# An LSTM step's i and g products, sums and tanh ahead of those of f, with other fill on TensorE and GpSimd's long instructions in halves

## The chip, the cores and the metric

The kernel runs on one core of a Trainium2 chip, written by hand against the five engines: TensorE (PE in the profile, PEld for its weight loads), VectorE (DVE), ScalarE (ACT), GpSimd (POOL) and the DMA queues of SyncE (SP). Engines run their own instruction lists and wait for one another by semaphores. The metric is the device time of the whole program in microseconds.

## The reference

Input x is (8 batches, 512 steps, 256 features) and cond (8, 256). Four layers follow one another, each added to its input:

- L0: a full Haar wavelet transform and its inverse with a gate computed from cond. The gate multiplies every level, so it comes to x * (2 + gate).
- L1: a mixture of experts over each token: a shared SwiGLU (256 -> 512 -> 256) and 8 experts with GELU (256 -> 256 -> 256), of which two are weighted by a sigmoid router.
- L2: an LSTM over the 512 steps: `A = x_t Wx + h Wh + b`, split into i, f, o (sigmoid) and g (tanh), `c = f c + i g`, `h = o tanh(c)`.
- L3: a leaky scan over the 512 steps: `gate = sigmoid(h Wh' + z_t Wz' + b)`, `h = tanh(h * leak + gate * z_t)`.

Outputs are float32. Both recurrences have 512 steps that must follow one another.

## The kernel before, in words

Everything is pipelined by LSTM step s. The tokens are cut into 32 chunks of 16 steps (128 tokens, STEPS = 16). Chunk c has its own clock v = s - base(c); table `PIECES` says at which v each piece of TensorE work of a chunk is issued: `up` (a tile of the experts' or the shared layer's first product, two k halves of three matmuls each, 128 columns), `down` (three matmuls of 256 columns), `gate` (a tile of x Wx for 8 steps: a bias matmul and six of 64 columns, into the same PSUM tiles in which the recurrent products are added), `turn` and `router`. In each step these pieces fill TensorE while the recurrence is on other engines. `fill_pieces` sorts those of a step by ORDER (gate, up, down, first gate, turn, router). The scan of L3 runs 11 steps behind (LAG = 11) in the same loop.

All products are split: a float32 operand is a float16 high and low part and three products are added. So h is written twice: `h_both[..., 0]` (high, L792, semaphore hi_ready) and `h_both[..., 1]` (low, L805, lo_ready); s of the scan likewise (`s_both`, high by ScalarE at L482, low by VectorE at L761, s_lo_ready).

One step on each engine, in program order:

- TensorE (loop at the end of `build`): wait hi_ready; low weights times h for two f tiles (4 matmuls), for four i/g tiles (8); wait lo_ready; high weights for f (4, then f_done), for i and g (8, then ig_done); the scan's low weights (`scan_low`, 4) or, every eighth step, `scan_inputs(p, 0)` (7); the first fill piece (not in those eighth steps); wait f_summed, as o shares its PSUM tile with f; o's 8 matmuls (o_done); the scan's high weights (4, s_done); the rest of the fill. All go through `add` at L830, so all have line L830.
- VectorE: `early(s)` (pieces of the mixture); the sum of f from PSUM (L748, `gate_sums`); s's low part (L761); the sum of i and g (L748); `late(s)` (one instruction of 256 columns in nearly every step: `hid_lo` L672, `hid_hi`/`hid` L661, `glu_tmp` L654, `moe_sum`); `parts` (L771: the two products f c and i g at once); the sum of o (L748); c (L777); the scan's sum (L782); a step of the router; h high (L792), h (L794), the scan's link (L799), h low (L805).
- ScalarE: GELUs, s high and `s_hist` (L482, L483), copies to float16, one tanh over i, g and f (L510, 48 columns), z's copy (L516), tanh of o (L519), tanh of c (L522), the scan's tanh (L525).
- GpSimd: low parts of x1 (L407), x2 (L414), z (L420) and the sum for y (L426), each behind lo_ready of the step (`behind_h`); then the scan's `leaked` (L438) and `s_add` (L397).

Of the kernel before, what the change touches and what calls it, by code (L numbers as in the profile page):

```python
# [7 lines left out]
ALU = mybir.AluOpType  # L8
# [33 lines left out]
def base(c):  # L42
# [3 lines left out]

PIECES = {
# [20 lines left out]
    20: [("gate", 0, 0), ("gate", 0, 1), ("gate", 0, 2), ("gate", 0, 3)],  # L68
    21: [("gate", 0, 4), ("gate", 0, 5), ("gate", 0, 6)],
# [43 lines left out]
def build(nc, x, cond, vec_cols, L0_W1, L0_W2, router_W, router_b, w1, w3, w2, W1e, W2e,  # L113
          Wx, Wh, bias_rows, L3_W, out):
    with ExitStack() as ctx:
# [194 lines left out]
        def _(sp):  # L310
# [22 lines left out]
            for s in range(BEGIN, END + 1):  # L333
# [4 lines left out]
                if p is not None:  # L338
                    sp.wait_ge(y_ready, p + 1)
                    sp.dma_start(out[:, :, PTOK * p:PTOK * (p + 1)], y[:, p % 2].rearrange("p k t b -> p k (t b)"))\  # L340
                        .then_inc(y_stored[p % 2], 16)
# [4 lines left out]
        def _(pool):  # L346
# [45 lines left out]

            def add_leaked(scan):
# [5 lines left out]
            for s in range(BEGIN, END + 1):  # L399
# [3 lines left out]
                for c, v in live(s):  # L403
                    if v == X1_SPLIT_AT and c > 0:
                        pool.wait_ge(x1_high, c + 1)
                        behind_h(s)
                        pool.tensor_tensor(x1_p[1][:, c % 2], x1T[:, c % 3], x1_p[0][:, c % 2], ALU.subtract)\  # L407
                            .then_inc(x1_low, 1)
# [13 lines left out]
                if p is not None:  # L422
                    wait(pool, y_stored[p % 2], 16 * (p // 2))
                    pool.wait_ge(s_hist_ready, PART * (p + 1))
                    behind_h(s)
                    pool.tensor_tensor(y[:, p % 2].rearrange("p k t b -> p k (t b)"), z_of[p % 2],  # L426
                                       s_hist[:, p % 2].rearrange("p k t b -> p k (t b)"), ALU.add).then_inc(y_ready, 1)
# [14 lines left out]
        def _(act):  # L442
# [43 lines left out]
            for s in range(BEGIN, END + 1):  # L486
# [20 lines left out]
                if 0 <= s < T:  # L507
                    now, then = cell_gates[:, s % 2], cell_gates[:, (s + 1) % 2]
                    act.wait_ge(ig_summed, s + 1)
                    act.activation(now[:, 0:3 * HB], gate_sums[:, s % 2, 0:3 * HB], ACT.Tanh, scale=0.5 / SCALE)\  # L510
                       .then_inc(igf_act, 1)
# [17 lines left out]
        def _(dve):  # L529
# [144 lines left out]
            def early(s):  # L674
# [3 lines left out]
                if p is not None:  # L678
# [3 lines left out]
                    wait(dve, y_ready, p - 1)  # L682
# [4 lines left out]
                for c, v in live(s):  # L687
# [20 lines left out]
                    if v == X1_SPLIT_AT and c == 0:  # L708
                        dve.wait_ge(x1_high, 1)
                        dve.tensor_tensor(x1_p[1][:, 0], x1T[:, 0], x1_p[0][:, 0], ALU.subtract).then_inc(x1_low, 1)  # L710
# [40 lines left out]
            for s in range(BEGIN, END + 1):  # L751
                scan = s - LAG
                early(s)
                if 0 <= s < T:
                    half = s // PART % 2
                    now, then = cell_gates[:, s % 2], cell_gates[:, (s + 1) % 2]
                    dve.wait_ge(f_done, s + 1)
                    summed(slice(2 * HB, 3 * HB), fo_ps[half], slice(0, 2), s).then_inc(f_summed, 1)
# [50 lines left out]
        def _(pe):  # L809
# [27 lines left out]
            def gate_tile(c, half, n):  # L837
# [77 lines left out]
            def router(c):  # L915
                pe.wait_ge(x1_low, c + 1)
# [138 lines left out]
```

## Time and profile before

| | us |
|---|---|
| median of 3 runs | 1252.82 (1252.62 to 1253.14) |
| the profiled execution | 1253.34 |
| its span, first to last instruction | 1251.5 |
| PE / PEld busy | 1189.9 / 1098.4 |
| DVE / ACT / POOL busy | 1115.3 / 758.5 / 424.2 |

The granted clock of TensorE is 1.00 of full speed in each 100 us stretch from 100 to 1100 and 0.91 in that from 1100 to 1200. Busy time of TensorE counts each matmul until its modelled end, and matmuls overlap: starts may lie 0.025 us apart and each lasts 0.17. So a busy share near 100% leaves room for stretches in which no matmul starts. In the timelines a line stands for one instruction, or for several alike that follow one another (x4), from the start of the first to the end of the last.

### The profile page before, as it was taken

To read this page: it belongs to the slowest core of one execution; us is meant where nothing else is said; L and a number is where in the kernel's file an instruction comes from. 1 tells how busy PE (TensorE), PEld (TensorE's weight loads), DVE (VectorE), ACT (ScalarE), POOL (GpSimd) and SP (SyncE) were. 2 spreads that over 40 slices of the span, in tenths; PEclk is the share of its full clock that TensorE was granted. 3 is DMA by queue.
4 is the path that set the end of the run, shared out by engine and by line. 5 is a ranking of instruction groups with operands and counts; after the bars stand their busy time and mean duration, and the time that the engine had idled before them with its cause. 6 is when DMAs were issued, how large, how long until landed. Compare 5 with 4: busy or idle time off the path is not lost.

```text
span 1251.5 us, 78858 instructions
## 1 busy us (share of the span) xinstructions
PE 1189.9 (95%) x31764; PEld 1098.4 (88%) x31764; DVE 1115.3 (89%) x7280; ACT 758.5 (61%) x3844; POOL 424.2 (34%) x1302
## 2 busy tenths in 40 slices
PE   4799999999999999999999999999999999999973
PEld 4689999999999999999999999999999999999863
DVE  5889999999999999999999999999999999999764
ACT  3556666666666666666666666666666666666543
POOL 3113333333333333333333333333332333332222
PEclk8999999999999999999999999999999999999855
DMA  9000000000000000000000000000000000000000
GB/s 305 7 7 11 13 9 10 13 12 11 13 13 12 7 13 12 11 13 12 9 10 13 12 11 13 13 9 11 12 13 11 13 13 8 6 9 8 6 7 8
DMA packets 34622, 22.44 MB, mean 18 GB/s; under 512 B 19280, under 2 KB 33232, under 8 KB 34256
## 3 DMA queue, kind: packets, MB, share of 16 engines
q1 hardware_dynamic: 33024, 17.31, 4.9%
q8 instruction: 249, 4.08, 1.3%
q14 instruction: 117, 0.96, 0.2%
q10 hardware_dynamic: 1232, 0.10, 0.1%
HBM read 13.20 MB, written 4.19 MB: 14 GB/s over the span
## 4 chain that ended last, share of the span: by engine, by line
PE 80%; DVE 12%; ACT 4%; issue 3%; POOL 1%; DMA 0%; ACTq 0%; POOLq 0%; DVEq 0%
PE fo_ps L830 21%; PE ig_ps L830 18%; PE up_ps L830 18%; PE tok_ps L830 15%; PE scan_ps L830 8%; DVE gate_sums L748 3%; ACT cell_gates L519 2%; DVE moe_sum L647 1%; DVE parts L771 1%; ACT tanh_c L522 1%; DVE h_both L792 1%; DVE hid_hi L661 1%; DVE glu_tmp L654 1%; DVE s_both L761 1%; DVE h L794 1%
## 5 line engine op out<-in xcount | busy, mean ns | idle before, releaser
L830 PE MATMUL fo_ps<-h_both,Wh_lo 128*128 128x8 f16 x4096 | 257.1, 168 | 20.2 <-DVE h_both L792 14.9
L830 PEld LDWEIGHTS fo_ps<-h_both,Wh_lo 128*128 128x128 f16 x4096 | 183.7, 97 | 91.0 <-DVE h_both L792 68.1
L830 PE MATMUL fo_ps<-h_both,Wh_hi 128*128 128x16 f16 x4096 | 250.7, 169 | 0.6
L438 POOL TENSOR_TENSOR leaked<-s_hist,leak 128x16 f32<-128x16 f32 x511 | 112.8, 221 | 395.3 <-ACT s_hist L483 395.3
L510 ACT ACTIVATE cell_gates<-gate_sums 128x48 f32<-128x48 f32 x512 | 124.4, 243 | 178.3 <-DVE gate_sums L748 177.8
L748 DVE TENSOR_REDUCE gate_sums<-fo_ps 128x16 f32<-128x32 f32 x1024 | 192.4, 188 | 36.9 <-PE fo_ps L830 31.1
L519 ACT ACTIVATE cell_gates<-gate_sums 128x16 f32<-128x16 f32 x512 | 110.4, 216 | 164.4 <-DVE gate_sums L748 162.4
L830 PE MATMUL up_ps<-x_hi,W1e_hi 128*128 128x128 f16 x1024 | 191.6, 219 | 2.8 <-DVE hid_hi L661 2.1
L830 PE MATMUL up_ps<-x_lo,W1e_hi 128*128 128x128 f16 x1024 | 191.9, 219 | 0.0
L830 PE MATMUL up_ps<-x_hi,W1e_lo 128*128 128x128 f16 x1024 | 191.7, 219 | 0.0
L482 ACT ACTIVATE s_both<-s_links 128x16 f16<-128x16 f32 x511 | 117.7, 230 | 106.0 <-DVE s_links L799 93.3
L830 PEld LDWEIGHTS fo_ps<-h_both,Wh_hi 128*128 128x128 f16 x4096 | 175.1, 96 | 1.9 <-DVE h_both L805 0.9
L830 PE MATMUL ig_ps<-h_both,Wh_hi 128*128 128x16 f16 x4096 | 176.4, 169 | 0.0
L830 PE MATMUL ig_ps<-h_both,Wh_lo 128*128 128x8 f16 x4096 | 174.9, 166 | 0.0
L397 POOL TENSOR_TENSOR s_add<-s_add,leaked 128x16 f32<-128x16 f32 x512 | 147.2, 288 | 74.4 <-POOL leaked L438 1.7
L830 PE MATMUL tok_ps<-W2e_hi,hid_hi 128*128 128x256 f16 x512 | 139.4, 272 | 4.3 <-DVE hid_lo L672 3.6
L830 PE MATMUL tok_ps<-W2e_lo,hid_hi 128*128 128x256 f16 x512 | 139.5, 272 | 0.0
L830 PE MATMUL tok_ps<-W2e_hi,hid_lo 128*128 128x256 f16 x512 | 139.5, 272 | 0.0
L830 PEld LDWEIGHTS ig_ps<-h_both,Wh_lo 128*128 128x128 f16 x4096 | 138.9, 96 | 0.0
L830 PEld LDWEIGHTS ig_ps<-h_both,Wh_hi 128*128 128x128 f16 x4096 | 138.9, 96 | 0.0
L830 PE MATMUL scan_ps<-s_both,leakW_lo 128*128 128x8 f16 x2048 | 124.2, 166 | 11.0 <-ACT s_both L482 11.0
L672 DVE TENSOR_TENSOR hid_lo<-hid,hid_hi 128x256 f16<-128x256 f32 x320 | 132.6, 415 | 0.0
(164 smaller groups left out, 4521.1 us busy)
## 6 DMA issues: line engine op xcount, KB each, us to landing
x_in<-x_dram SPq DMA_DIRECT2D x32, 128.0 KB, 2.9
out_dram<-y SPq DMA_DIRECT2D x64, 64.0 KB, 2.0
W1e_sb<-W1e_dram SPq DMA_DIRECT2D x4, 512.0 KB, 9.2
W2e_sb<-W2e_dram SPq DMA_DIRECT2D x4, 512.0 KB, 8.9
w_sb<-w_dram SPq DMA_DIRECT2D x3, 512.0 KB, 7.9
Wx_sb<-Wx_dram SPq DMA_DIRECT2D x1, 1024.0 KB, 10.0
Wh_sb<-Wh_dram SPq DMA_DIRECT2D x1, 1024.0 KB, 11.2
gateW<-L_W_dram SPq DMA_DIRECT2D x2, 256.0 KB, 3.4
```

Of the source, the lines that this page charges most:

```text
L397: pool.tensor_tensor(add[:, :, :, 1], add[:, :, :, 0], leaked[:, :, :], ALU.add).then_inc(add_ready, 1)
L438: pool.tensor_tensor(leaked[:, :, :], was, leak[:, :, :], ALU.mult).then_inc(leaked_ready, 1)
L482: act.activation(s_both[:, (scan + 1) % 2, :, 0, :], s_pre, ACT.Tanh, scale=0.5).then_inc(s_hi_ready, 1)
L510: act.activation(now[:, 0:3 * HB], gate_sums[:, s % 2, 0:3 * HB], ACT.Tanh, scale=0.5 / SCALE)\
L519: act.activation(now[:, 4 * HB:5 * HB], gate_sums[:, s % 2, 3 * HB:4 * HB], ACT.Tanh, scale=0.5 / SCALE)
L522: act.activation(tanh_c[:, :], then[:, 3 * HB:4 * HB], ACT.Tanh, scale=0.5).then_inc(tanh_done, 1)
L647: ins = dve.scalar_tensor_tensor(out=moe_sum[:, :], in0=got, scalar=combine[:, c % 2, q - SHARED:q - SHARED + 1], in1=moe_sum[:, :], op0=A ...
L654: dve.scalar_tensor_tensor(out=glu_tmp[:, q, :], in0=gate_tanh[:, q, :], scalar=1.0, in1=up_ps[q][:, 0:2, :].rearrange("p a n -> p (a n)") ...
L661: return dve.scalar_tensor_tensor(out=to[:, (UNITS * c + q) % 3], in0=glu_tmp[:, q, :], scalar=0.5 / SCALE ** 2, in1=up_ps[q][:, 2:4, :].r ...
L672: dve.tensor_tensor(hid_p[1][:, r], hid[:, r], hid_p[0][:, r], ALU.subtract).then_inc(hid_ready, 1)
L748: return dve.tensor_reduce(gate_sums[:, s % 2, to].rearrange("p (j b) -> p j b", b=B), ps[:, :, tiles, at:at + B].rearrange("p a j b -> p ...
L830: return mm(to, w, a, start=start, stop=True, skip_group_check=True)
```

## The change

Four edits. (1) Order of i, g and f: on TensorE the i/g products go ahead of those of f, in the low and in the high part; on VectorE s's low part comes first, then the sum of i and g, then that of f; on ScalarE one tanh over 48 columns becomes one over i and g (32) and one over f (16), igf_act after the second. (2) `ahead_of_o`: where the first fill piece is a gate tile and the next a whole `up`, the first half of the `up` also goes ahead of o; in the steps with the scan's inputs the first piece now goes ahead of o as well. (3) The first two matmuls of gate tile 4 move from v = 21 to v = 20. (4) On GpSimd the low part of x1 and the sum for y are done in two halves, over k; the second half waits for s_lo_ready (`behind_s_lo`) in the same step. The counts of x1_low and y_ready double.

```diff
-    20: [("gate", 0, 0), ("gate", 0, 1), ("gate", 0, 2), ("gate", 0, 3)],
-    21: [("gate", 0, 4), ("gate", 0, 5), ("gate", 0, 6)],
+    20: [("gate", 0, 0), ("gate", 0, 1), ("gate", 0, 2), ("gate", 0, 3), ("gate", 0, 4, 0, 2)],
+    21: [("gate", 0, 4, 2, 7), ("gate", 0, 5), ("gate", 0, 6)],
...
@@ gpsimd
+            def behind_s_lo(scan):
+                if 0 <= scan < T - 1:
+                    pool.wait_ge(s_lo_ready, scan + 2)
...
                     if v == X1_SPLIT_AT and c > 0:
                         pool.wait_ge(x1_high, c + 1)
-                        behind_h(s)
-                        pool.tensor_tensor(x1_p[1][:, c % 2], x1T[:, c % 3], x1_p[0][:, c % 2], ALU.subtract)\
-                            .then_inc(x1_low, 1)
+                        for k in range(KD):
+                            if k == 0:
+                                behind_h(s)
+                            else:
+                                behind_s_lo(scan)
+                            pool.tensor_tensor(x1_p[1][:, c % 2, k], x1T[:, c % 3, k], x1_p[0][:, c % 2, k],
+                                               ALU.subtract).then_inc(x1_low, 1)
...
                     pool.wait_ge(s_hist_ready, PART * (p + 1))
-                    behind_h(s)
-                    pool.tensor_tensor(y[:, p % 2].rearrange("p k t b -> p k (t b)"), z_of[p % 2],
-                                       s_hist[:, p % 2].rearrange("p k t b -> p k (t b)"), ALU.add).then_inc(y_ready, 1)
+                    for k in range(KD):
+                        if k == 0:
+                            behind_h(s)
+                        else:
+                            behind_s_lo(scan)
+                        pool.tensor_tensor(y[:, p % 2, k].rearrange("p t b -> p (t b)"), z_of[p % 2][:, k],
+                                           s_hist[:, p % 2, k].rearrange("p t b -> p (t b)"), ALU.add)\
+                            .then_inc(y_ready, 1)
...
@@ scalar
-                    act.activation(now[:, 0:3 * HB], gate_sums[:, s % 2, 0:3 * HB], ACT.Tanh, scale=0.5 / SCALE)\
-                       .then_inc(igf_act, 1)
+                    act.activation(now[:, 0:2 * HB], gate_sums[:, s % 2, 0:2 * HB], ACT.Tanh, scale=0.5 / SCALE)
+                    act.wait_ge(f_summed, s + 1)
+                    act.activation(now[:, 2 * HB:3 * HB], gate_sums[:, s % 2, 2 * HB:3 * HB], ACT.Tanh,
+                                   scale=0.5 / SCALE).then_inc(igf_act, 1)
...
@@ vector
-                if 0 <= s < T:
-                    half = s // PART % 2
-                    now, then = cell_gates[:, s % 2], cell_gates[:, (s + 1) % 2]
-                    dve.wait_ge(f_done, s + 1)
-                    summed(slice(2 * HB, 3 * HB), fo_ps[half], slice(0, 2), s).then_inc(f_summed, 1)
                 if 0 <= scan - 1 < T - 1:
                     dve.wait_ge(s_hist_ready, scan)
...
                 if 0 <= s < T:
+                    half = s // PART % 2
+                    now, then = cell_gates[:, s % 2], cell_gates[:, (s + 1) % 2]
                     dve.wait_ge(ig_done, s + 1)
                     summed(slice(0, 2 * HB), ig_ps[half], slice(0, 4), s).then_inc(ig_summed, 1)
+                    dve.wait_ge(f_done, s + 1)
+                    summed(slice(2 * HB, 3 * HB), fo_ps[half], slice(0, 2), s).then_inc(f_summed, 1)
                 late(s)
...
@@ tensor
+            def ahead_of_o(pieces, one):
+                ahead, rest = pieces[:1], pieces[1:]
+                if not one and ahead and ahead[0][2][0] == "gate" and rest and rest[0][2][0] == "up" and len(rest[0][2]) == 3:
+                    order, c, piece = rest[0]
+                    return ahead + [(order, c, piece + (0,))], [(order, c, piece + (1,))] + rest[1:]
+                return ahead, rest
...
                     pe.wait_ge(hi_ready, s + 1)
+                    for j in range(4):
+                        low_weights(ig_ps, j, IG_TILES[j])
                     for j in range(2):
                         low_weights(fo_ps, j, FO_TILES[j])
-                    for j in range(4):
-                        low_weights(ig_ps, j, IG_TILES[j])
                     pe.wait_ge(lo_ready, s + 1)
+                    for j in range(4):
+                        ins = high_weights(ig_ps, j, IG_TILES[j])
+                    ins.then_inc(ig_done, 1)
                     for j in range(2):
                         ins = high_weights(fo_ps, j, FO_TILES[j])
                     ins.then_inc(f_done, 1)
-                    for j in range(4):
-                        ins = high_weights(ig_ps, j, IG_TILES[j])
-                    ins.then_inc(ig_done, 1)
...
-                    if p is None:
-                        fill(pieces[:1])
-                        pieces = pieces[1:]
+                    ahead, pieces = ahead_of_o(pieces, p is not None)
+                    fill(ahead)
                     pe.wait_ge(f_summed, s + 1)
```

## Rows read from the trace of the kernel before

**Rows 1.** The page's part 4, shares of the chain that ended last, by engine.

```profile
PE 80%; DVE 12%; ACT 4%; issue 3%; POOL 1%; DMA 0%; ACTq 0%; POOLq 0%; DVEq 0%
```

**Rows 2.** List of waits: engine and line waiting, releaser, us in total, times, longest.

```profile
PEld fo_ps L830 <- DVE h_both L792: 68.1, 292, 1.0
```

**Rows 3.** Timeline of step 242: start us, us, engine, line, operation, out<-in [idle before <-releaser].

```profile
611.51 0.21 ACT L483 ACTIVATE s_hist<-s_links 128x16 f32<-128x16 f32 x1
...
611.78 0.19 DVE L748 TENSOR_REDUCE gate_sums<-fo_ps 128x16 f32<-128x32 f32 x1
...
611.81 0.22 POOL L438 TENSOR_TENSOR leaked<-s_hist,leak 128x16 f32<-128x16 f32 x1 [1.44 <-ACT s_hist L483]
...
611.88 0.17 DVE L761 TENSOR_TENSOR s_both<-s_hist,s_both 128x16 f16<-128x16 f32 x1
...
611.98 0.22 DVE L748 TENSOR_REDUCE gate_sums<-ig_ps 128x32 f32<-128x64 f32 x1
...
612.12 0.42 DVE L672 TENSOR_TENSOR hid_lo<-hid,hid_hi 128x256 f16<-128x256 f32 x1
...
612.24 0.24 ACT L510 ACTIVATE cell_gates<-gate_sums 128x48 f32<-128x48 f32 x1 [0.23 <-DVE gate_sums L748]
...
612.51 0.19 DVE L771 SCALAR_TENSOR_TENSOR parts<-cell_gates 128x32 f32<-128x32 f32 x1
...
612.62 0.18 DVE L748 TENSOR_REDUCE gate_sums<-fo_ps 128x16 f32<-128x32 f32 x1
...
612.84 0.22 ACT L519 ACTIVATE cell_gates<-gate_sums 128x16 f32<-128x16 f32 x1 [0.36 <-DVE gate_sums L748]
...
612.96 0.20 ACT L522 ACTIVATE tanh_c<-cell_gates 128x16 f32<-128x16 f32 x1
```

**Rows 4.** Timeline of step 242, TensorE: first matmuls of the step, of o, of the next.

```profile
611.18 0.26 PE L830 MATMUL fo_ps<-h_both,Wh_lo 128*128 128x8 f16 x4
...
612.09 0.24 PE L830 MATMUL fo_ps<-h_both,Wh_lo 128*128 128x8 f16 x4
...
613.43 0.26 PE L830 MATMUL fo_ps<-h_both,Wh_lo 128*128 128x8 f16 x4
```

**Rows 5.** Timeline of step 243: the sum of f, and o's first matmuls.

```profile
614.02 0.19 DVE L748 TENSOR_REDUCE gate_sums<-fo_ps 128x16 f32<-128x32 f32 x1 [0.36 <-PE fo_ps L830]
...
614.27 0.26 PE L830 MATMUL fo_ps<-h_both,Wh_lo 128*128 128x8 f16 x4
```

**Rows 6.** Timelines of steps 247 and 249: GpSimd's long instruction and L761.

```profile
622.90 0.52 POOL L426 TENSOR_TENSOR y<-s_add,s_hist 128x128 f32<-128x128 f32 x1 [1.21 <-DVE h_both L805]
...
623.20 0.25 DVE L761 TENSOR_TENSOR s_both<-s_hist,s_both 128x16 f16<-128x16 f32 x1
...
627.43 0.48 POOL L420 TENSOR_TENSOR z_lo<-s_add,z_hi 128x128 f16<-128x128 f32 x1 [1.41 <-DVE h_both L805]
...
627.75 0.19 DVE L761 TENSOR_TENSOR s_both<-s_hist,s_both 128x16 f16<-128x16 f32 x1
```

**Rows 7.** Timeline of VectorE in a step with y's sum under way.

```profile
841.92 0.60 DVE L672 TENSOR_TENSOR hid_lo<-hid,hid_hi 128x256 f16<-128x256 f32 x1
```

**Rows 8.** Timelines of TensorE: steps 252 and 254, first matmuls, o's, the next step's.

```profile
633.99 0.26 PE L830 MATMUL fo_ps<-h_both,Wh_lo 128*128 128x8 f16 x4
...
634.87 0.25 PE L830 MATMUL fo_ps<-h_both,Wh_lo 128*128 128x8 f16 x4
...
638.48 0.26 PE L830 MATMUL fo_ps<-h_both,Wh_lo 128*128 128x8 f16 x4
...
639.40 0.25 PE L830 MATMUL fo_ps<-h_both,Wh_lo 128*128 128x8 f16 x4
...
640.77 0.24 PE L830 MATMUL fo_ps<-h_both,Wh_lo 128*128 128x8 f16 x4
```

**Rows 9.** Timelines of the scan's last steps, VectorE and GpSimd.

```profile
1235.24 0.17 DVE L761 TENSOR_TENSOR s_both<-s_hist,s_both 128x16 f16<-128x16 f32 x1 [0.41 <-ACT s_hist L483]
1235.29 0.22 POOL L438 TENSOR_TENSOR leaked<-s_hist,leak 128x16 f32<-128x16 f32 x1 [1.08 <-ACT s_hist L483]
```

More of the change, by code:

```diff
@@ L338, in _ @@
                 if p is not None:
-                    sp.wait_ge(y_ready, p + 1)
+                    sp.wait_ge(y_ready, KD * (p + 1))
                     sp.dma_start(out[:, :, PTOK * p:PTOK * (p + 1)], y[:, p % 2].rearrange("p k t b -> p k (t b)"))\
@@ L681, in early @@
                     dve.wait_ge(x2_ready, 2 * c + half + 1)
-                    wait(dve, y_ready, p - 1)
+                    wait(dve, y_ready, KD * (p - 1))
                     dve.scalar_tensor_tensor(
@@ L709, in early @@
                         dve.wait_ge(x1_high, 1)
-                        dve.tensor_tensor(x1_p[1][:, 0], x1T[:, 0], x1_p[0][:, 0], ALU.subtract).then_inc(x1_low, 1)
+                        dve.tensor_tensor(x1_p[1][:, 0], x1T[:, 0], x1_p[0][:, 0], ALU.subtract).then_inc(x1_low, KD)
                     for q in HID_EARLY_AT:
@@ L835, in add_split, with gate_tile @@
                 return add(to, W[0], a[1])
-            def gate_tile(c, half, n):
+            def gate_tile(c, half, n, first=0, end=7):
                 which, j = TILES[n]
@@ L847, in gate_tile @@
                     pe.wait_ge(x2_low, 2 * c + half + 1)
-                add(to, bias_parts[:, :], pick_tok[:, tile], start=(j == 0))
-                for k in range(KD):
-                    ins = add_split(to, [w[:, k, cols] for w in Wx_p], [a[:, k, toks] for a in x2_p])
+                if first == 0:
+                    add(to, bias_parts[:, :], pick_tok[:, tile], start=(j == 0))
+                products = [(k, w_part, a_part) for k in range(KD) for w_part, a_part in ((0, 0), (1, 0), (0, 1))]
+                for k, w_part, a_part in products[max(first - 1, 0):end - 1]:
+                    ins = add(to, Wx_p[w_part][:, k, cols], x2_p[a_part][:, k, toks])
                 if half == 1 and n == len(TILES) - 1:
@@ L870, in up @@
                     if q == 0:
-                        pe.wait_ge(x1_low, c + 1)
+                        pe.wait_ge(x1_low, KD * (c + 1))
                         wait(pe, gelu_done, E * c - 1)
@@ L915, in router @@
             def router(c):
-                pe.wait_ge(x1_low, c + 1)
+                pe.wait_ge(x1_low, KD * (c + 1))
                 if c == 0:
@@ L960, in _ @@
                     pe.wait_ge(hi_ready, s + 1)
+                    for j in range(4):
+                        low_weights(ig_ps, j, IG_TILES[j])
                     for j in range(2):
                         low_weights(fo_ps, j, FO_TILES[j])
+                    pe.wait_ge(lo_ready, s + 1)
                     for j in range(4):
-                        low_weights(ig_ps, j, IG_TILES[j])
-                    pe.wait_ge(lo_ready, s + 1)
+                        ins = high_weights(ig_ps, j, IG_TILES[j])
+                    ins.then_inc(ig_done, 1)
                     for j in range(2):
```

## The prediction

> **What bounds the kernel now.** I read the chain of waits first: 80% of it is TensorE, 12% VectorE [rows 1]. That looks like a kernel bound by TensorE, but the list of waits says how: 292 times TensorE's weight loads stand idle until VectorE has written the new h (68.1 us) [rows 2]. So in most steps TensorE's queue runs dry just before h arrives, and the LSTM's own loop sets the step. The timeline of a plain step (number 242) shows the loop. Count from its first matmul, 611.18, to that of the next step, 613.43: 2.25 us [rows 4]. The sum of f starts at +0.60, the low part of s (L761) at +0.70, the sum of i and g at +0.80, one tanh over i, g and f at +1.06, `parts` at +1.33, the sum of o at +1.44; tanh of o, tanh of c and h follow in a fixed train, 0.81 us from the start of o's sum to the next step [rows 3, 4]. The o products start at +0.91 and so are ready before the sum of o wants them.
>
> I write m for the step modulo 16; a chunk of 16 steps repeats. By the same timelines the steps of a chunk last 2.24 to 2.27 us except m = 3 (2.33), 7 (2.31), 11 (2.44), 14 (2.29) and 15 (2.30), 36.4 us in all. TensorE idles 1.06 us of that; nothing of TensorE's work is removed, so this is all that any change of order can win, 30 times: 33 us.
>
> **Distances that the sum uses**, all from rows: a recurrent matmul every 0.025 us (eight of them lie between the sums of f and of i, g) [rows 3]; a VectorE sum starts 0.04 after the products' end; the sum of i, g holds VectorE for 0.14 (611.98 to 612.12), that of f for 0.10; a ScalarE tanh of 16 columns holds the engine 0.12 (612.84 to 612.96) and ends 0.22 after its start, one of 48 columns ends 0.24 after it; 0.035 from VectorE's end to ScalarE's start and back [rows 3]. TensorE waits for the sum of f before it touches o's columns; where that wait is the last one (step 243), o's first matmul comes 0.06 after the end of the sum: 614.02 + 0.19 = 614.21, then 614.27 [rows 5]. From that matmul o's sum can start at the earliest 0.39 later (eight matmuls, one drain of 0.17, 0.04, and 0.01 where the queue had stood).
>
> **i and g ahead of f, in a plain step.** Products of i, g are ready 4 matmuls (0.10) earlier, so their sum starts at +0.70. L761 now comes first: `s_hist` ends at +0.54 (611.51 + 0.21) and L761 starts at +0.58, done in time. The sum of f has its products at +0.80 but VectorE only at 0.70 + 0.135 = +0.83; it ends at +1.02 (it ended at +0.79). The tanh of i, g starts at 0.70 + 0.22 + 0.035 = +0.96; f's own tanh waits for ScalarE, and one of 32 columns I take at 0.135, the 0.12 of 16 columns and about 0.01 for the next 16 (48 columns end 0.02 later than 16): +1.09, end +1.31. `parts` can start at +1.34, where it was +1.33. Nothing is won here: what i and g gain, f's second instruction takes back, and the 0.42 us VectorE instruction in between (now from +0.94) ends at about +1.33 anyway.
> The price is at o. Its wait ends at 1.02 + 0.06 = +1.075, where o started at +0.91. The half `up` piece put ahead (three matmuls of 0.056) fills TensorE until +1.08, so TensorE loses nothing, but o's sum starts at 1.08 + 0.39 = +1.47 instead of +1.44: **+0.03 per plain step** (m = 0, 2, 5, 6, 8; m = 4 as well, less 0.01). Bounds: if the sum of f follows that of i, g after 0.11 (as another sum does), 0.00; if ScalarE holds 0.15 and f's sum starts 0.02 later, +0.05.
>
> **Where no fill covers the wait.** `ahead_of_o` adds the half piece only if the first piece is a gate and the second a whole `up`. m = 9 and 12 have half an `up` alone: TensorE is through at +0.88 (633.99 to 634.87) [rows 8], waits to +1.075 (0.19), and had only 0.06 to 0.07 idle at the step's end. m = 12: +0.13. m = 14 has the rest of a gate tile (5 matmuls, through at +0.86 where o started at 639.40, +0.92 [rows 8]) and has no idle at all: 638.48 to 640.77 is 2.29 of matmuls. Two matmuls move to m = 13 (-0.06). m = 3: both the 7 inputs of the scan and the gate tile lie ahead, until +1.01; idle 0.06 where it was 0.03, and the step is full: +0.03.
>
> **GpSimd against L761.** y runs from 622.90 to 623.42 and L761, started at 623.20, takes 0.25 and ends 0.03 after it; beside z's low part (627.43, 0.48) it takes 0.19, again to 0.03 after [rows 6], and beside x1's low part (0.67, m = 11) 0.38 by the same pattern. Alone it takes 0.17. So L761 ends 0.03 after the end of a GpSimd instruction that runs when it starts. Moved to +0.58 it meets them earlier: they start at +0.38, after h's low part, and z_lo takes 0.48 (to +0.86), x2's low part 0.43 or 0.48. The sum of i, g starts 0.08 before L761's end: at +0.82 with z_lo, no earlier than now, and f's sum follows at +0.95, to +1.14. o starts at +1.19, its sum at +1.59: **+0.15** in m = 1. In m = 9 TensorE stalls 1.19 - 0.88 = 0.31 less its 0.07: **+0.24**. m = 13: the step before ran late by TensorE, which brings GpSimd 0.10 ahead: +0.03. m = 14: x2_lo to +0.81, L761 to +0.84, f's sum ends at +1.08, o at +1.14: stall 0.28, less the two matmuls' 0.06: **+0.22**. m = 10 follows a step that TensorE ends 0.10 late, so its x1 copy on ScalarE is out of the way: +0.02.
> What the halves win: x1's first half (I estimate 0.43, the time of x2's low part, which has as many columns) ends at +0.81, L761 at +0.84, the sum of i, g starts at +0.76 against +1.00, and o's sum at +1.53 against +1.63: m = 11 **-0.10**. y's half I estimate at 0.35, between leaked's 0.22 for 16 columns and the whole 0.52 for 128: it is gone by +0.73 and L761 costs nothing. But its second half waits for L761 and starts about 0.08 after it, +0.84 to +1.19, and there runs into `hid_lo`. One late `hid_lo`, at 841.92, started while a y had 0.30 left and took 0.60 [rows 7] instead of 0.42 [rows 3]: it lost what y had left beyond its own first 0.12. `hid_lo` from +0.94 with 0.25 left loses 0.12: `parts` at +1.45, o's sum at +1.56 against +1.50: m = 7 **+0.05**. m = 15 comes after the late m = 14, so the second half is nearly through: **-0.04**.
> The page "SBUF — State Buffer" of the Trainium skill (Who interferes with whom) says that an instruction of VectorE with two SBUF inputs and a GpSimd instruction that reads SBUF exclude each other for the whole instruction, whoever starts first. It would spare the second half of x1, whose neighbour `hid_hi` reads one input from PSUM; row and rule agree on `hid_lo`.
>
> **The sum.** Per chunk: plain 5 x 0.03 and m = 4: 0.03 -> 0.18; m = 1: 0.13 to 0.15, 3: 0.03, 7: 0.05, 9: 0.24, 10: 0.02, 11: -0.10, 12: 0.13, 13: 0.03, 14: 0.22, 15: -0.04. Together 0.9 us, 2.5% of 36.4. Times 30.5 chunks (512 steps less the last, which have no fill): 27.5 us. In the last 21 steps, at the lower of the two clock levels for a good part, o starts from f's sum too: 0.03 to 0.12 each, 1.5 us. The profiled execution took 1253.34 us (span 1251.5), 0.5 above the median of 1252.82: 1253.3 + 29 = 1282.3, as a median **1282 us**. Lower end of this case: 0.00 in plain steps and z_lo's steps at half price, 1266; upper end: 0.05 in plain steps and all TensorE stalls longer by 0.03, 1298.
>
> **Rivals.**
> *The halves win and the rest is covered: faster, 1244.* If f's sum ended by +0.99, o's sum would stay behind `parts` at +1.44, where it is; the stalls of m = 9, 12, 14 would have to vanish in the 1.06 us idle; then L761 free of y and x1 gives 0.19 + 0.06 + 0.05 = 0.30 us a chunk, 9 us. It decides at one point, the start of f's sum: at +0.83 it loses, at +0.80, when its products are ready, it wins. For it: o had 0.14 us of slack. Against it: f's sum is queued behind the longest sum on VectorE, and m = 14 has no idle. 0.13.
> *Gain and loss cancel: 1253.* The same gain against stalls only in the three uncovered steps. 0.04.
> *The lock goes to GpSimd in every step: 1310.* L761 now starts at +0.58, and GpSimd's `leaked` at +0.63 (611.81). If `leaked` held L761 until +0.85, its sum would be no earlier than now in all steps and f's end 0.1 later: 0.1 more in some nine steps a chunk, 28 us. Against it: in the last steps of the scan L761 starts at 1235.24, `leaked` at 1235.29, the same distance, and L761 takes 0.17 [rows 9]. 0.05. The rule of the Trainium skill's page "SBUF — State Buffer" (Who interferes with whom), the first to start blocks the other, would give L761 the pair here; by it, this row agrees.
> Something else slower, such as a lower granted clock with TensorE idle more: 0.02.
>
> **The numbers.** Forecast 0.76, with its own range 1266 to 1298; rivals as said. A time within 0.2% (2.5 us) is what a measurement can't tell from no change. Slower 0.83, same 0.04, faster 0.13. The range 1250 to 1300 leaves out most of the faster case and the 1310 one.
>
> **What would show it.** Right: in a plain step the sum of f starts about 0.13 after that of i, g and not when its products are ready; o's sum starts 0.39 after o's first matmul and no longer 0.11 after `parts`; TensorE's waits for the sum of f, of which the list of waits now has next to nothing, grow to some 20 us; L761 takes over 0.25 us beside z_lo and x2_lo and 0.17 beside y; `hid_lo` takes over 0.5 in m = 7. Wrong: `parts` clearly before +1.30, or o's sum still right behind it.

## The result and the profile after

The changed kernel takes 1291.1 us (median of 4 runs, 1289.3 to 1292.2) where the kernel before, on the same chip, takes 1252.7 (1252.3 to 1253.1): a ratio of 1.030, with a 95% interval of 1.0288 to 1.0312. It is 38.4 us slower, at the same mean granted clock (0.967, before 0.968). The forecast was 1282, range 1250 to 1300.

Three lines of the changed kernel's page: span, busy time by engine, and the chain that ended last.

```profile
span 1288.7 us, 79466 instructions
...
PE 1221.7 (95%) x31764; PEld 1102.1 (86%) x31764; DVE 1140.5 (88%) x7280; ACT 806.7 (63%) x4356; POOL 457.1 (35%) x1397
...
PE 43%; DVE 43%; ACT 8%; issue 4%; POOL 1%; DMA 0%; ACTq 0%; POOLq 0%; DVEq 0%
```

VectorE had 12% of that chain before [rows 1] and has 43% now. The list of waits says which of its instructions TensorE waits for (engine and line waiting, releaser: us in total, times, longest):

```profile
PEld ig_ps L846 <- DVE h_both L808: 75.8, 330, 0.8
...
PEld fo_ps L846 <- DVE gate_sums L765: 35.7, 155, 1.0
...
PE fo_ps L846 <- DVE gate_sums L765: 3.7, 12, 0.8
```

The wait for h is where it was [rows 2]. New is the wait for the sum of f: 35.7 and 3.7 us, where the kernel before shows 2.2 and 1.6:

```profile
PEld fo_ps L830 <- DVE gate_sums L748: 2.2, 4, 1.0
...
PE fo_ps L830 <- DVE gate_sums L748: 1.6, 3, 0.9
```

A plain step, number 246, starts at 638.85. Its timeline without what lies beside the loop (start us, us, engine line op out<-in):

```profile
638.85 0.35 PE L846 MATMUL ig_ps<-h_both,Wh_lo 128*128 128x8 f16 x8
...
639.43 0.17 DVE L773 TENSOR_TENSOR s_both<-s_hist,s_both 128x16 f16<-128x16 f32 x1
...
639.55 0.23 DVE L765 TENSOR_REDUCE gate_sums<-ig_ps 128x32 f32<-128x64 f32 x1
...
639.69 0.18 DVE L765 TENSOR_REDUCE gate_sums<-fo_ps 128x16 f32<-128x32 f32 x1
...
639.79 0.41 DVE L689 TENSOR_TENSOR hid_lo<-hid,hid_hi 128x256 f16<-128x256 f32 x1
639.80 0.23 ACT L525 ACTIVATE cell_gates<-gate_sums 128x32 f32<-128x32 f32 x1
...
639.93 0.25 PE L846 MATMUL fo_ps<-h_both,Wh_lo 128*128 128x8 f16 x4
639.94 0.20 ACT L527 ACTIVATE cell_gates<-gate_sums 128x16 f32<-128x16 f32 x1
...
640.17 0.19 DVE L787 SCALAR_TENSOR_TENSOR parts<-cell_gates 128x32 f32<-128x32 f32 x1
...
640.32 0.19 DVE L765 TENSOR_REDUCE gate_sums<-fo_ps 128x16 f32<-128x32 f32 x1
```

Read it against [rows 3, 4]. The sum of i, g starts at +0.70 (it was +0.80), that of f at +0.84, 0.14 behind it; `parts` at +1.32, 0.01 earlier than before. So much for what the new order gives. TensorE touches o at +1.08 (it was +0.91), o's sum starts at +1.47, 0.39 later, and the step takes 2.285 us instead of 2.25. All 16 steps of a chunk, where m is the step's number modulo 16 (median lengths over the run, first matmul to first matmul, worked out from the traces; us):

```
m         0     1     2     3     4     5     6     7     8     9    10    11    12    13    14    15    sum
before  2.246 2.262 2.250 2.328 2.239 2.246 2.250 2.312 2.245 2.255 2.245 2.439 2.246 2.250 2.286 2.302 36.40
after   2.283 2.395 2.284 2.353 2.342 2.282 2.285 2.346 2.283 2.504 2.270 2.336 2.521 2.276 2.509 2.270 37.54
change  +.037 +.133 +.034 +.025 +.103 +.036 +.035 +.034 +.038 +.249 +.025 -.103 +.275 +.026 +.223 -.032 +1.14
forecast +.03 +.14  +.03  +.03  +.03  +.03  +.03  +.05  +.03  +.24  +.02  -.10  +.13  +.03  +.22  -.04  +0.90
```

The two profiled executions differ by 37.2 us. Of these 33.7 lie in steps 1 to 490 (1119.05 and 1152.76 us), where the forecast had 27.5; 1.5 in the last 21 steps (47.8 and 49.3), as forecast; 0.4 behind them; and 1.5 ahead of step 1. That step starts at 60.6 in the kernel before and at 62.1 in the changed one, but between 60.6 and 63.1 in the traces of all the kernels below, whatever their order, so this last part isn't shown to be the change's. Two steps carry most of the 0.24 that the forecast is short in a chunk: m = 12 with 0.15 and m = 4 with 0.07.

Both follow a step that turns z into the scan's inputs. Step 243 (m = 3) starts at 631.88, step 244 at 634.23. The timeline from the scan's sum on:

```profile
633.75 0.19 DVE L798 TENSOR_REDUCE s_sums<-scan_ps 128x16 f32<-128x32 f32 x1
...
633.92 0.16 DVE L613 MAX8 best<-biased 128x8 f32<-128x8 f32 x1
...
633.98 0.23 ACT L542 ACTIVATE s_turn<-s_sums 128x16 f32<-128x16 f32 x1
...
634.00 0.16 DVE L808 SCALAR_TENSOR_TENSOR h_both<-cell_gates,tanh_c 128x16 f16<-128x16 f32 x1
...
634.24 0.23 DVE L815 TENSOR_TENSOR_SCAN s_links<-s_turn,s_add 128x32 f32<-128x32 f32 x1
634.38 0.15 DVE L821 TENSOR_TENSOR h_both<-h,h_both 128x16 f16<-128x16 f32 x1
...
634.44 0.24 PE L846 MATMUL fo_ps<-h_both,Wh_lo 128*128 128x8 f16 x4
634.59 0.36 PE L846 MATMUL ig_ps<-h_both,Wh_hi 128*128 128x16 f16 x8
```

The scan's products stand behind o and behind the second half of its inputs in TensorE's queue. With o 0.23 later, the scan's sum L798 starts at +1.87, where in step 246 it starts at +1.66. The router's MAX8 (L613) is queued behind it and ahead of h, whose high part comes at +2.12 instead of +2.05; the scan's link L815 waits for `s_turn` on ScalarE and starts 0.01 into the next step, and the low part of h (L821) queues behind it: at +0.15 of step 244, not +0.08. TensorE's low weights are through with the matmuls of 634.44, and its high ones begin at 634.59, after L821. In m = 12 the same chain puts the low part of h at +0.22 and the sum of i, g at +0.83, and the step ends 0.15 later than forecast.

The other two steps that lose most, m = 9 and m = 14, went as forecast. Step 249 (m = 9) starts at 645.77. Its timeline with GpSimd's instruction, TensorE's last fill and o's first matmul:

```profile
646.15 0.48 POOL L430 TENSOR_TENSOR z_lo<-s_add,z_hi 128x128 f16<-128x128 f32 x1 [1.44 <-DVE h_both L821]
...
646.35 0.32 DVE L773 TENSOR_TENSOR s_both<-s_hist,s_both 128x16 f16<-128x16 f32 x1
...
646.59 0.21 DVE L765 TENSOR_REDUCE gate_sums<-ig_ps 128x32 f32<-128x64 f32 x1
...
646.59 0.22 PE L846 MATMUL up_ps<-x_lo,w_hi 128*128 128x128 f16 x1
...
646.72 0.17 DVE L765 TENSOR_REDUCE gate_sums<-fo_ps 128x16 f32<-128x32 f32 x1
...
646.95 0.26 PE L846 MATMUL fo_ps<-h_both,Wh_lo 128*128 128x8 f16 x4
```

`z_lo` ends at 646.63; L773, queued since +0.58, ends at 646.67 and took 0.32 (it was 0.19 [rows 6]). The sums follow, o starts at +1.18, and TensorE stood 0.31 us after its last fill (646.59 to 646.95, of which 0.056 is the matmul).

### The profile page after: what moved, and what is told of

The parts are those of the page before. It is cut to its first block, busy times and chain, and to the rows that moved or that the text cites. A ratio compares the mean times of both kernels' runs of the same rounds, so it can differ in the third digit from the quotient of the medians.

```text
span 1288.7 us, 79466 instructions
## 1 busy us (share of the span) xinstructions
PE 1221.7 (95%) x31764; PEld 1102.1 (86%) x31764; DVE 1140.5 (88%) x7280; ACT 806.7 (63%) x4356; POOL 457.1 (35%) x1397
## 4 chain that ended last, share of the span: by engine, by line
PE 43%; DVE 43%; ACT 8%; issue 4%; POOL 1%; DMA 0%; ACTq 0%; POOLq 0%; DVEq 0%
PE fo_ps L846 10%; PE ig_ps L846 10%; PE up_ps L846 9%; DVE gate_sums L765 9%; PE tok_ps L846 8%; PE scan_ps L846 6%; DVE moe_sum L664 5%; DVE s_both L773 4%; DVE hid_lo L689 4%; DVE h L810 3%; ACT cell_gates L536 3%; DVE parts L787 3%; DVE h_both L821 3%; DVE s_links L815 2%; ACT tanh_c L539 2%
## 5 line engine op out<-in xcount | busy, mean ns | idle before, releaser
L846 PE MATMUL fo_ps<-h_both,Wh_lo 128*128 128x8 f16 x4096 | 253.2, 168 | 12.3 <-DVE gate_sums L765 3.7
L453 POOL TENSOR_TENSOR leaked<-s_hist,leak 128x16 f32<-128x16 f32 x511 | 123.6, 242 | 384.6 <-ACT s_hist L498 384.5
L846 PEld LDWEIGHTS fo_ps<-h_both,Wh_lo 128*128 128x128 f16 x4096 | 173.3, 96 | 44.1 <-DVE gate_sums L765 35.7
L846 PE MATMUL up_ps<-x_hi,W1e_hi 128*128 128x128 f16 x1024 | 204.4, 219 | 2.4 <-DVE hid_hi L678 1.8
L846 PE MATMUL up_ps<-x_lo,W1e_hi 128*128 128x128 f16 x1024 | 204.5, 219 | 0.0
L846 PE MATMUL up_ps<-x_hi,W1e_lo 128*128 128x128 f16 x1024 | 204.3, 219 | 0.0
L525 ACT ACTIVATE cell_gates<-gate_sums 128x32 f32<-128x32 f32 x512 | 117.5, 229 | 136.7 <-DVE gate_sums L765 112.3
L846 PE MATMUL ig_ps<-h_both,Wh_lo 128*128 128x8 f16 x4096 | 181.2, 168 | 13.5 <-DVE h_both L808 13.3
L403 POOL TENSOR_TENSOR s_add<-s_add,leaked 128x16 f32<-128x16 f32 x512 | 151.9, 297 | 74.0 <-POOL leaked L453 1.3
L773 DVE TENSOR_TENSOR s_both<-s_hist,s_both 128x16 f16<-128x16 f32 x511 | 109.9, 215 | 32.7 <-ACT s_hist L498 30.7
```

The costliest lines, as they stand in the source:

```text
L403: pool.tensor_tensor(add[:, :, :, 1], add[:, :, :, 0], leaked[:, :, :], ALU.add).then_inc(add_ready, 1)
L453: pool.tensor_tensor(leaked[:, :, :], was, leak[:, :, :], ALU.mult).then_inc(leaked_ready, 1)
L525: act.activation(now[:, 0:2 * HB], gate_sums[:, s % 2, 0:2 * HB], ACT.Tanh, scale=0.5 / SCALE)
L773: dve.tensor_tensor(s_both[:, scan % 2, :, 1, :], s_hist[:, (scan - 1) // PART % 2, :, (scan - 1) % PART, :], s_both[:, scan % 2, :, 0, :] ...
L846: return mm(to, w, a, start=start, stop=True, skip_group_check=True)
```

## The experiments

Each kernel was timed beside the kernel before on its chip; ratios are to that. Short names: *halves* is GpSimd's part of the change, *fill* TensorE's half `up` piece ahead of o, *order* the rest.

**The parts alone.** The kernel before with the halves alone (a1), with the order alone (a2), with the fill alone (a3), and the changed kernel with f put back in front, which is halves and fill together (b4). The edits, cut to their core:

```
a1 (to the kernel before; y, and x1's low part likewise)
-  behind_h(s)
-  pool.tensor_tensor(y[:, p % 2], z_of[p % 2], s_hist[:, p % 2], ALU.add)
+  for k in range(KD):
+      behind_h(s) if k == 0 else behind_s_lo(scan)
+      pool.tensor_tensor(y[:, p % 2, k], z_of[p % 2][:, k], s_hist[:, p % 2, k], ALU.add)
a2 (to the kernel before)
-  tensor: f, then i, g      vector: sum f, s low, sum i g      scalar: tanh(i, g, f)
+  tensor: i, g, then f      vector: s low, sum i g, sum f      scalar: tanh(i, g), tanh(f)
a3 (to the kernel before)
-  if p is None: fill(pieces[:1]); pieces = pieces[1:]
+  ahead, pieces = ahead_of_o(pieces, p is not None); fill(ahead)
b4 (to the changed kernel)
-  the + line of a2
+  the - line of a2
```

> The kernel before with only GpSimd's two halves (x1's low part, the sum for y). Theory A (the loss is o's late start; the halves by themselves win): in m = 11 the sum of i and g comes 0.19 earlier, in m = 7 and 15 0.08 earlier where VectorE's hid_lo doesn't meet the second half; 0.2 to 0.3 us a chunk, so 1243 to 1247 us. Theory C (the second halves cost what the first ones win, by hid_lo or parts): 1251 to 1256 us.

> The kernel before with only the new order of i, g and f on TensorE, VectorE and ScalarE, no half up ahead of o, gate tile 4 whole, GpSimd's instructions whole. Theory A: TensorE stands from the end of its one piece (+0.91) to the end of f's sum (+1.075) in every plain step and in the scan's input steps from +0.81, so the steps become bound by TensorE: some 2.3 us a chunk more than before, 1320 to 1328 us. Theory B (the cost is in the path over the second tanh to parts and doesn't depend on the fill): no more than the changed kernel, 1285 to 1295 us.

> The kernel before with only the fill: half an up ahead of o, one piece ahead of o in the steps with the scan's inputs, gate tile 4 split. Theory A: o starts at +1.08 whatever the order of f, so its sum comes at +1.47 and plain steps lose the same 0.03; the scan's sum comes late in m = 3; m = 14 wins 0.04: 1256 to 1262 us. Theory B: no loss, as parts is untouched: 1251 to 1253 us.

> The changed kernel with f first again on all three engines, all else of the change kept (halves and fill). Theory A: the gain of the halves and the loss of a3 add up, 1247 to 1254 us; the order of i, g and f alone is then worth nearly all of the 38 us. Theory C: 1255 us or more.

Measured: a1 1253.35 us, 0.9994 (0.9985 to 1.0004). a2 1322.8, 1.055 (1.0526 to 1.0565). a3 1260.4, 1.0052 (1.0035 to 1.007). b4 1260.7, 1.0054 (1.0037 to 1.0071).

So the order costs about 31 of the 38 us beside halves and fill (1.030 less 1.0054), and 69 without the fill: in a2 the plain steps m = 0, 2, 5 and 6 last 2.37 to 2.38 (m = 8, which has more ahead of o, 2.27), and TensorE's loads wait for f's sum 234 times:

```profile
PEld fo_ps L831 <- DVE gate_sums L750: 60.7, 234, 1.1
```

The fill is needed by the order and costs 6 to 7 us alone. It moves o from +0.91 to +1.08 with f's sum where it was. Step 246 of a3, from 623.39, o's first matmul and o's sum:

```profile
624.47 0.25 PE L830 MATMUL fo_ps<-h_both,Wh_lo 128*128 128x8 f16 x4
...
624.86 0.19 DVE L748 TENSOR_REDUCE gate_sums<-fo_ps 128x16 f32<-128x32 f32 x1
```

o's sum starts at +1.47 and the step lasts 2.28: the whole 0.03 of such a step. m = 8 is another case: in the kernel before it already has a whole `up` ahead of o, which starts at +1.05 and not at +0.91. There the fill changes nothing (a3 +0.00) and the order alone costs the 0.03 (a2). The fill alone also costs 0.10 in m = 4, as much as the whole change does, and 0.04 in m = 15; m = 3 and m = 14 win 0.04 each.

The halves alone give nothing, and the theory that they win 6 to 10 us fell, here and in b4: m = 11 did fall by the expected 0.195 (2.439 to 2.245), but m = 7 rose by 0.02, m = 15 by 0.04 and m = 0 by 0.07. Step 247 (m = 7) of a1 starts at 624.17; VectorE and GpSimd:

```profile
624.58 0.35 POOL L438 TENSOR_TENSOR y<-s_add,s_hist 128x64 f32<-128x64 f32 x1 [1.21 <-DVE h_both L818]
...
624.97 0.23 DVE L761 TENSOR_REDUCE gate_sums<-ig_ps 128x32 f32<-128x64 f32 x1
...
625.11 0.41 DVE L685 TENSOR_TENSOR hid_lo<-hid,hid_hi 128x256 f16<-128x256 f32 x1
...
625.12 0.61 POOL L438 TENSOR_TENSOR y<-s_add,s_hist 128x64 f32<-128x64 f32 x1 [0.19 <-DVE s_both L774]
...
625.50 0.28 DVE L784 SCALAR_TENSOR_TENSOR parts<-cell_gates 128x32 f32<-128x32 f32 x1
```

The sum of i, g is on time (+0.80), so the first half costs nothing. The second starts 0.01 after `hid_lo`, is held by it and takes 0.61 where the first took 0.35; being late, it then holds `parts`, which takes 0.28 instead of 0.19, and o's sum starts at +1.53. In m = 15 it also delays what GpSimd does next (`s_add` and the power for the gates, 1.65 us long), so that `leaked` of m = 0 comes at +1.33 and holds `parts` there. The page "SBUF — State Buffer" of the Trainium skill (Who interferes with whom) has the later of two such instructions fully blocked while the first runs. The direction agrees; the size in these rows is smaller: after `hid_lo` ends at 625.52 y needs 0.21 more, not its whole 0.35.

**The tanh of f.** The changed kernel with one tanh over 48 columns that waits for both sums (a4), or for the sum of f alone, which VectorE makes after the other (a5):

```
-  act.wait_ge(ig_summed, s + 1)                                 (stays in a4)
-  act.activation(now[:, 0:2 * HB], ...)
   act.wait_ge(f_summed, s + 1)
-  act.activation(now[:, 2 * HB:3 * HB], ...).then_inc(igf_act, 1)
+  act.activation(now[:, 0:3 * HB], ...).then_inc(igf_act, 1)
```

> The changed kernel, but i, g and f under one tanh of 48 columns again, after the sum of f. Theory A (o's sum is what VectorE waits for, parts has 0.04 of room): parts stays at +1.32 to +1.34 and the time at 1289 to 1293 us. Theory B (the second ScalarE instruction is the cost): faster by 0.02 or more a step, 1280 us or less.

> The changed kernel with one tanh over i, g and f behind one wait, that for the sum of f. In a4 the second wait put the tanh at +1.115, 0.06 later than 0.035 after f's sum. If that second wait is all that a4 lost: tanh at +1.06, parts at +1.33, o's sum still at +1.47, the time that of the changed kernel within 3 us, 1288 to 1293 us. If one tanh is itself slower on this path: 1300 us.

Measured: a4 1301.4 us, 1.038 (1.0362 to 1.0398), slower than either theory had it. a5 1291.7, 1.0295 (1.0281 to 1.0308), the same as the changed kernel. Step 242 of a4, from 634.14:

```profile
634.98 0.18 DVE L762 TENSOR_REDUCE gate_sums<-fo_ps 128x16 f32<-128x32 f32 x1
...
635.26 0.24 ACT L524 ACTIVATE cell_gates<-gate_sums 128x48 f32<-128x48 f32 x1 [0.30 <-DVE gate_sums L762]
...
635.53 0.19 DVE L784 SCALAR_TENSOR_TENSOR parts<-cell_gates 128x32 f32<-128x32 f32 x1
```

The same step of a5, from 629.84:

```profile
630.67 0.18 DVE L761 TENSOR_REDUCE gate_sums<-fo_ps 128x16 f32<-128x32 f32 x1
...
630.89 0.24 ACT L523 ACTIVATE cell_gates<-gate_sums 128x48 f32<-128x48 f32 x1 [0.23 <-DVE gate_sums L761]
...
631.16 0.19 DVE L783 SCALAR_TENSOR_TENSOR parts<-cell_gates 128x32 f32<-128x32 f32 x1
```

From the start of f's sum to the tanh it is 0.28 in a4 and 0.22 in a5. The second wait is an instruction of ScalarE's queue of its own (the trace has it at +1.05, where a5's tanh starts, and a4's tanh at +1.11); `parts` moves from +1.33 to +1.39, past what o's sum leaves free, and o's sum from +1.47 to +1.50. The page "Perfetto Trace Analysis" of the Trainium skill (Identifying Dependency Chains) says that an instruction waiting on several engines may have such an instruction put ahead of it; here both waits are for VectorE, and it is there too. With one wait, `parts` stands at +1.33 as in the changed kernel: f's own tanh neither costs nor gains, since o's sum sets the step.

**The scan's inputs.** In the changed kernel, both tiles of the scan's inputs and the scan's low products go ahead of o in m = 3 and 11, the gate or `up` piece behind it (b1):

```
   if p is not None:
       scan_inputs(p, 0)
+      scan_inputs(p, 1)
+      scan_low()
 ...
-  ahead, pieces = ahead_of_o(pieces, p is not None); fill(ahead)
+  if p is None: ahead, pieces = ahead_of_o(pieces, False); fill(ahead)
 ... o ...
-  if p is not None: scan_inputs(p, 1); scan_low()
```

> The changed kernel, but in the steps with the scan's inputs (m = 3, 11) both input tiles and the scan's low weights stand ahead of o, and the first fill piece behind it. Tests the step that the forecast left out: the scan's sum at +1.87 in m = 3, which holds up h (+2.12 instead of +2.05) and, by the scan's link, h's low part, so that m = 4 and 12 start their high weights late. If that is it: the scan's sum at about +1.7, h's low part at +0.08 in m = 4 and 12, those steps 0.07 and 0.15 shorter, together 0.15 to 0.25 us a chunk: 1283 to 1287 us. If the length of m = 12 comes from TensorE's wait for f's sum alone: 1290 to 1292 us.

Measured: 1284.2 us, 1.0242 (1.0224 to 1.0259), 7 us less than the changed kernel. VectorE in steps 243 (from 628.71) and 244 (from 631.03):

```profile
630.41 0.18 DVE L796 TENSOR_REDUCE s_sums<-scan_ps 128x16 f32<-128x32 f32 x1
...
630.80 0.17 DVE L806 SCALAR_TENSOR_TENSOR h_both<-cell_gates,tanh_c 128x16 f16<-128x16 f32 x1
...
631.11 0.16 DVE L819 TENSOR_TENSOR h_both<-h,h_both 128x16 f16<-128x16 f32 x1
```

The scan's sum is back at +1.70, the low part of h at +0.08 of the next step. m = 12 falls from 2.521 to 2.394 (+0.15 over before, forecast +0.13), m = 4 from 2.342 to 2.285, m = 3 from 2.353 to 2.319; nothing else moves by more than 0.006. These three give 0.22 us a chunk, 0.19 after what the other steps take; steps 1 to 490 are 5.7 us shorter. This is the term that the forecast left out.

**The uncovered stalls.** The changed kernel with the second piece ahead of o as well in m = 9, 12 and 14 (b2; m = 11, which the expectation also names, turns the scan's inputs and is left out by `not one`), and with the low part of s behind the sum of f, so that GpSimd can't hold the sums (b3):

```
b2  def ahead_of_o(pieces, one):
 +      if not one and ahead and (len(ahead[0][2]) > 3 or ahead[0][2][:3] == ("gate", 0, 4)):
 +          return pieces[:2], pieces[2:]
b3  vector: sum of i and g, sum of f, then s low part (L773)
```

> The changed kernel with a second piece ahead of o where the first is a part of an up or of gate tile 4 (m = 9, 11, 12, 14). If TensorE's stalls of 0.2 to 0.3 in m = 9, 12 and 14 stretch those steps: 0.1 less in m = 9, 0.2 less in m = 14, 0.1 less in m = 12, some of it given back in the steps behind them (y and x1's copy meet others again): 0.2 to 0.4 us a chunk, 1279 to 1285 us. If they lie beside other work: 1290 to 1292 us.

> The changed kernel with the scan's low part (L773) behind the sum of f on VectorE. Theory A: L773 no longer meets z_lo and x2_lo, so f's sum comes at +0.83 in m = 1, 9 and 14 too (0.06 to 0.11 less each), but late work and parts move 0.09 back in every step, parts to +1.42 and o's sum to +1.53: 0.05 more in some nine steps. In all 1290 to 1303 us. If the contention with GpSimd were the larger part of the loss: under 1283 us.

Measured: b2 1291.6, 1.0303 (1.0286 to 1.032); b3 1292.9, 1.0314 (1.0297 to 1.0331). Neither gains. b2 takes 0.09 out of m = 9 and 0.17 out of m = 14, but the steps behind them give it back: m = 13 +0.11 (2.276 to 2.388), m = 15 +0.10, m = 0 and m = 10 +0.02. A step that TensorE ends late had put GpSimd ahead of TensorE and VectorE. In m = 13 `x2_lo` holds L773 in both kernels (0.31, where 0.17 is its length alone), but in the changed kernel from +0.47, so that the sum of i, g still starts at +0.70; in b2 from +0.58, and the sum starts at +0.82. In m = 15 y's second half now holds `hid_lo` (0.55, in the changed kernel 0.42). In m = 12 a whole `up` piece pushes o to +1.35. b3 takes 0.10 to 0.11 out of m = 1, 9 and 12 and 0.05 out of m = 14, and pays 0.03 to 0.04 in each plain step, 0.07 in m = 7 and 0.16 in m = 15. The low part of s now stands ahead of `hid_lo`, and `parts` comes at +1.42 in a plain step; in m = 7 and 15 y's second half starts only at +1.17 to +1.18 and holds `parts`, which takes 0.34 instead of 0.19.

**A version that is faster.** If halves by rows lose their second half to `hid_lo`, halves by tokens don't have to: y of the first four of eight steps can be summed three steps earlier (c3: the kernel before, x1's low part in halves, y so split). The kernel before with the fill changed where TensorE had no idle (c4: both scan input tiles ahead of o, gate tile 4 cut in two), and both together (c2):

```
c3  +  p = part_at(s, Y_AFTER - 3)
    +  ... pool.wait_ge(s_hist_ready, PART * p + PART // 2); behind_h(s); y_tokens(p, 0)
       p = part_at(s, Y_AFTER)
    +  ... y_tokens(p, 1)
c4     scan_inputs(p, 0)
    +  scan_inputs(p, 1)          # was behind o
    -  20: [..., ("gate", 0, 3)],                    21: [("gate", 0, 4), ...]
    +  20: [..., ("gate", 0, 3), ("gate", 0, 4, 0, 2)],  21: [("gate", 0, 4, 2, 7), ...]
```

> The kernel before with x1's low part in the halves of the change, but y's sum halved by tokens: the first four steps of the part three iterations earlier (m = 4, 12), the other four where the sum was, both right behind h's low part. If the halves lost their gain only through y's second half (hid_lo holds it, it holds parts, and its delay moves the power and leaked into m = 0), then no half meets hid_lo: m = 11 -0.19, m = 7 and 15 -0.06 each, m = 0 as before; 0.3 us a chunk, 1242 to 1246 us. If halves cost by their number: 1251 us or more.

> The kernel before with that fill alone (gate tile 4 split, both scan input tiles ahead of o), nothing on GpSimd changed. m = 14 -0.04, m = 3 -0.03, m = 15 the same or 0.02 more (it no longer starts late, so y meets the scan's low part fully): 1250 to 1252.5 us.

> The same, and of the fill what costs no plain step: gate tile 4 split, and both scan input tiles ahead of o in m = 3 and 11 (TensorE doesn't wait there, and the scan's sum isn't late). m = 14 -0.04, m = 3 -0.03 on top of c3: 1239 to 1245 us.

Measured against before at 1254.8: c3 1246.6, 0.9940 (0.9928 to 0.9953); c4 1253.4, 0.9995 (0.9986 to 1.0003); c2 1246.35, 0.9934 (0.9922 to 0.9946). c3 is 0.6% faster than the kernel before, though at 1246.6 just outside the 1242 to 1246 expected (a chunk is 0.28 us shorter, of which m = 11 gives 0.19 and m = 15 0.07): m = 7 gave 0.017 and not 0.06. Step 247 of c3 starts at 620.37:

```profile
620.75 0.35 POOL L399 TENSOR_TENSOR y<-s_add,s_hist 128x64 f32<-128x64 f32 x1 [1.19 <-DVE h_both L823]
621.05 0.22 POOL L456 TENSOR_TENSOR leaked<-s_hist,leak 128x16 f32<-128x16 f32 x1
...
621.07 0.23 DVE L779 TENSOR_TENSOR s_both<-s_hist,s_both 128x16 f16<-128x16 f32 x1
...
621.22 0.21 DVE L766 TENSOR_REDUCE gate_sums<-ig_ps 128x32 f32<-128x64 f32 x1
```

y's half is all but gone when L779 starts, but `leaked` comes 0.06 later than in a plain step (+0.68, there +0.62), and L779 ends 0.03 after `leaked`, as it did after y: the same hold, one instruction on. c4 wins 0.04 in m = 3 and 14 each and has it taken back: m = 15, no longer late, meets y in full (2.343, +0.04). In c2 the same happens in m = 4 (2.282, +0.04), where y's early half puts `leaked` ahead of L779. c2 and c3 can't be told apart; c2 misses the 1239 to 1245 us expected and c4 the 1250 to 1252.5, as both expectations left out or set too low what other steps give back.

## Why the prediction was right, and where it was wrong

**i and g ahead of f.** Right in the plain steps with a half `up` (m = 0, 2, 5, 6). The sum of f came 0.14 after that of i, g (forecast 0.13), o's first matmul at +1.083 (+1.075), o's sum 0.39 later, `parts` at +1.32 (+1.34). Such a step lost 0.035, forecast 0.03. m = 8 lost as much, but the prediction has its o at +0.91, and it was at +1.05; it came out because f's sum puts o at +1.075 there too.

**The stalls in m = 9 and 14, and m = 1.** Right within 0.01 each. Their reason, L773 ending 0.03 to 0.04 after GpSimd's long instruction, is in step 249's rows.

**m = 12 and m = 4.** Wrong, by 0.15 and 0.07. The stall at o was sized right: in m = 12 TensorE stands 0.19 before o, as forecast. What failed is the step "m = 3: both the 7 inputs of the scan and the gate tile lie ahead ...: +0.03", which looked at TensorE's fullness alone and didn't follow what is queued behind o: the scan's sum, then h's high part, the link, and the low part of h. The same holds for m = 11, whose own length came out (-0.10) while its late link was paid by m = 12. b1 moves only these products, and the fill piece of m = 3 and 11 behind o, and gets 7 of the 9 us by which the forecast was short.

**m = 3.** Its own number came out, +0.025 for +0.03, but by luck. The forecast had TensorE full there, as it was before: h's high part came at +2.02, as in a plain step, but the step lasted 2.33 and not 2.25. After the change h's high part comes at +2.12, and the step ends 0.23 behind it, as in a plain step (+2.05, 2.28). So h sets the length, late by the same chain; in b1, with h at +2.09, m = 3 takes 2.319, less than before the change.

**GpSimd.** m = 11 -0.10 as forecast, m = 7 +0.034 for +0.05, m = 15 -0.032 for -0.04. `hid_lo` in m = 7 (step 247, from 641.13):

```profile
641.54 0.81 POOL L440 TENSOR_TENSOR y<-s_add,s_hist 128x64 f32<-128x64 f32 x2 [1.26 <-DVE h_both L821]
...
641.71 0.21 DVE L773 TENSOR_TENSOR s_both<-s_hist,s_both 128x16 f16<-128x16 f32 x1
...
642.08 0.55 DVE L689 TENSOR_TENSOR hid_lo<-hid,hid_hi 128x256 f16<-128x256 f32 x1
...
642.56 0.20 DVE L787 SCALAR_TENSOR_TENSOR parts<-cell_gates 128x32 f32<-128x32 f32 x1
```

It took 0.55, between 0.42 [rows 3] and 0.60 [rows 7], and `parts` came at +1.42. L773 took 0.21 beside y, for which the forecast had 0.17: y's half is 0.35 long as estimated, but starts at +0.41 and not +0.38. In m = 11 x1's second half, at +0.92, takes 0.43 like the first, and `hid_hi` beside it 0.40: neither is held. That agrees with the case that the prediction excepts by the Trainium skill's page "SBUF — State Buffer" (Who interferes with whom), one input from PSUM.

**The rivals.** The faster case hung on f's sum starting at +0.80; it started at +0.84. The case in which `leaked` holds L773 in every step fell too: L773 takes 0.17 in step 246, beside a `leaked` at 639.48. Beside that rival the prediction reads [rows 9] as agreeing with the rule of the Trainium skill's page "SBUF — State Buffer" (Who interferes with whom), that the first to start blocks the other. The row bears out half of it: L761, the first, isn't held, but `leaked`, 0.05 behind it, takes 0.22 as elsewhere. In [rows 3] `leaked` starts 0.07 ahead of L761, and neither is longer for it. "Gain and loss cancel" asked for a gain in the halves; a1 shows that without the new order they have none. A lower granted clock played no part (0.967, before 0.968).

**The range.** Its upper end doesn't follow from its terms. 0.02 more in six steps and 0.03 more in the three stalls are 0.21 us a chunk, 6 us, so 1288 and not 1298. The measured 1291 lies inside the range by that slack, and not because the missing term was allowed for.

**A sign that was sized wrong.** TensorE's waits for f's sum grew to 39 us, not "some 20". The forecast's own three stalls (0.19, 0.31, 0.28) by 31 chunks are already 24; and TensorE also stands 0.11 in m = 1 and 0.15 in m = 11, where its fill ends before o may start, 8 us more. Those two are inside the lengths forecast for these steps, only not in that count. The rest is gaps of up to 0.06 in m = 3, 8, 10 and 13.

## What to carry to other kernels

When an instruction on a queue is made late, follow everything queued behind it, into the next step, and not only the wait at its front: the forecast had the price of o right and missed the scan's products behind o. Moving work up within a loop did not pay where the last input stayed: here i and g won 0.10 us and waited for f and the 0.42 us instruction between, while o paid 0.17. And what an edit wins in one step is to be summed over the whole period: three edits that shortened one or two steps (a1, b2, c4) lost it again in others, because GpSimd's long instruction then met another one of VectorE's.

## What the runs showed of the hardware beyond that

- A second wait on a ScalarE instruction cost 0.06 us (a4 against a5, +1.11 for +1.05), though the sum of i, g that it also waits for had ended at +0.92.
- An instruction of GpSimd that starts 0.01 after a VectorE instruction with two SBUF inputs took 0.61 instead of 0.35, and then held the next such instruction by 0.09 (a1, step 247). A GpSimd instruction that starts 0.02 before a short one of VectorE holds it until 0.03 after its own end (c3, step 247).
- A late step of TensorE shields the next one: GpSimd's long instruction follows h, the sums on VectorE follow TensorE's products, so it is through, or nearly, when they are wanted (changed kernel, m = 10, 13 and 15). b2 and c4 took the delay away and paid 0.02 to 0.11 in the step behind.
